# Dealing the tap sets of an attention stage's side work 3, 1, 1, 3, with shorter row weights and the exponential's bias on ScalarE

## The chip, the core and the metric

One core of one Trainium2 chip runs the whole program. The metric is device time in microseconds (us) of one execution. The engines in play are PE (TensorE, matmuls), DVE (VectorE), ACT (ScalarE), POOL (GpSimd, which here only issues DMAs) and SP (SyncE, which issues the others). Each engine works through its own list of instructions in order, and engines meet only at semaphores.

## What is computed

A chain of four residual convolution layers on an image batch of shape (2, 128, 64, 64): layer 0 is a deformable convolution, layer 1 a mixture of convolutions, layer 2 an attention, layer 3 a windowed attention. The change touches the kernel's attention, layer 2, whose core per image is

```python
att = jnp.einsum('bhnd,bhdm->bhnm', q, k) * SCALE
att = jnp.einsum('bhnm,gh->bgnm', att, w_th1) + b_th1[None, :, None, None]
att = jax.nn.softmax(att, axis=-1)
att = jnp.einsum('bhnm,gh->bgnm', att, w_th2) + b_th2[None, :, None, None]
net = jnp.einsum('bhnm,bhmd->bhnd', att, v)
```

with 8 heads, 4096 queries and 4096 keys. The kernel puts a second piece of work beside the attention of image 0: the last stage of layer 0 for image 1. That stage gathers, for each pixel and each of 74 taps, four corner values of 64 channels, weighs them, adds the four corners, multiplies by the tap's channel weights and adds up the taps.

## The kernel before

**The attention.** `attention` runs once for each image. Queries go in *blocks* of 16 (`QB`), which with 8 heads fill 128 partitions. Four blocks (`NJ`, counted j = 0 to 3) make a *group* of 64 queries, two groups (half 0 and half 1) a *pair*, and 32 pairs an image. The first pair is written out, 31 run in a hardware loop on each engine. For one block the 4096 keys go in four *chunks* of 1024, called c0 to c3 here:

- PE computes the scores of a chunk into one of two PSUM buffers (`score`, L1233, 6 matmuls).
- DVE takes each row's negated maximum over the chunk (`top`, L1427) and adds a constant to get the exponential's bias (L1428).
- ACT computes the exponential with that bias and the row's sum (`exps`, L1365). Only then may PE fill the same buffer with the scores two chunks later.
- When all four chunks are done, DVE computes the block's row weights (`weights`, L1440 to L1448): the factor of each chunk relative to the row's largest maximum (`row_top` L1433 on DVE, `factor` L1371 on ACT), the normaliser, and from both the matrices `mixw`, [128 x 128] for each chunk.
- PE multiplies the exponentials by `mixw`, which mixes the heads and transposes (`mix`, L1247), ACT copies the result out of PSUM (`copy_mix`, L1376), and at the end of a group PE multiplies it by the values (`weighted_values`, L1273).

The order is written out by hand. While block n is mixed, block n+1 is finished and block n+2 begun: in block n, PE does score c2 of n+1, mix, score c3 of n+1, mix, score c0 of n+2, mix, score c1 of n+2, mix. The values matmuls of a group are spread over its last block and the next group's first: blocks j = 0 and j = 3 hold 16 of the group's 32 value tiles each, blocks j = 1 and j = 2 none. ACT takes, in each quarter of a block, two copies and then one exponential.

DVE's order in block n is: `top` of c2, first half of tap set *a* (`weigh`, `join_corners`), `top` of c3, `row_top`, `queries` (the next block's queries, three operations), second half of *a* (`sum_taps`), in j = 1 also `rectify` of the last group, `weigh` of set *a*+1, `top` of c0, `weights`, rest of *a*+1, `top` of c1, in j = 1 also `add_x`. So each block takes two sets.

**The side work.** The 74 taps of a tile of 128 pixels are split into 16 sets: ten of 5 taps (0 to 9), six of 4 taps (10 to 15). A pair of the attention takes one tile. POOL gathers set after set into a ring of two buffers (`gather`): it waits until the set two before has been used (`patches_used`, released by `sum_taps` after its reduction, L1499), issues the load of the tap weights (L1188) and one indirect DMA for each tap (L1191). After set 1 it also loads the next tile's indices and weights, after set 13 two tiles for the end. DVE waits for the gather in `weigh` (L1480), joins corners (L1485, L1487), multiplies by the tap weights (L1493), sums over the taps (L1499) and adds (L1502). `finish_tile` (L1510) closes a tile one pair later, in half 0, j = 3.

Every DVE result that a later DVE instruction reads goes through `step.link`, which makes DVE wait for its own instruction before it goes on. The second image's attention is the same without side work.

## Time and profile before

| | us |
|---|---|
| median of 3 runs (17608.32 to 17621.34) | 17617.2 |
| the profiled execution's own time | 17619.92 |
| its span in the trace | 17618.3 |
| PE busy | 12220.7 (69%) |
| DVE busy | 10622.6 (60%) |
| POOL busy | 7620.4 (43%) |
| ACT busy | 5078.2 (29%) |

The shares are means over very different stages. The first 6.96 ms are layer 0, 1 and projections for image 0; then the attention of image 0 with the side work runs to about 12.2 ms; then layer 1 and the projections of image 1, its attention from about 12.6 to 17.1 ms, and layer 3. In the rows below, a number such as 9269.90 is a start time in us from the span's start, and what stands in brackets at a row's end is the idle time of the engine before it and what ended that.

### The profile page before, as it was taken

How to read it: one execution, taken by the hardware profiler on the slowest of the kernel's cores; microseconds unless marked ns; L12 is line 12 of the kernel's file. 1: busy time of each engine (PE TensorE's matmuls, PEld its weight loads, DVE VectorE, ACT ScalarE, POOL GpSimd, SP SyncE). 2: the span in 40 equal slices, each digit the busy share in tenths (PEclk: the TensorE clock that was granted, in tenths of full speed). 3: DMA queues.
4: the chain of work that ended last, by engine and by line, in shares of the span. 5: the costliest groups of instructions: out<-in, count | busy, mean ns of one | idle time of the engine just before them, and what ended most of it. 6: DMA issues, size and time to landing. Idle time of an engine off the chain costs nothing. (4 is left out here: it accounts for less than half of the span.)

```text
span 17618.3 us, 328700 instructions
## 1 busy us (share of the span) xinstructions
PE 12220.7 (69%) x123156; PEld 8685.8 (49%) x123156; DVE 10622.6 (60%) x18618; ACT 5078.2 (29%) x9372; POOL 7620.4 (43%) x7580
## 2 busy tenths in 40 slices
PE   2323231544444417998889888887899999999987
PEld 1000000311111103777777777775488888888866
DVE  3666666466666652778788778776244444444444
ACT  0000000000000001444444444443255555555542
POOL 3777777577777751555555555553000000000000
PEclk8666665766667758999999999998899999999999
DMA  5334333433333332233333333332200000000000
GB/s 150 103 103 123 103 103 103 115 98 99 99 99 100 100 101 91 77 81 81 80 81 81 80 80 82 82 80 84 70 3 3 3 3 3 3 3 3 3 29 23
DMA packets 654345, 1238.62 MB, mean 70 GB/s; under 512 B 334002, under 2 KB 373810, under 8 KB 649196
## 3 DMA queue, kind: packets, MB, share of 16 engines
q0 software_dynamic: 360960, 994.30, 20.4%
q1 hardware_dynamic: 244480, 206.85, 3.9%
q8 instruction: 1043, 17.09, 0.4%
q10 hardware_dynamic: 47488, 17.32, 0.4%
q14 instruction: 374, 3.06, 0.1%
HBM read 1135.97 MB, written 117.63 MB: 71 GB/s over the span
## 5 line engine op out<-in xcount | busy, mean ns | idle before, releaser
L1427 DVE TENSOR_REDUCE at_ntop<-at_p_s 128x1 f32<-128x1024 f32 x2060 | 2522.0, 1224 | 2919.1 <-PE at_p_s L1233 2808.5
L1247 PE MATMUL at_p_mix<-at_mixw,at_prob 128*128 128x128 f32 x32768 | 4143.3, 280 | 0.0
L1247 PEld LDWEIGHTS at_p_mix<-at_mixw,at_prob 128*128 128x128 f32 x32768 | 4001.2, 195 | 248.0 <-issue 18.8
L1376 ACT ACTIVATE at_att<-at_p_mix 128x512 f32<-128x512 f32 x4096 | 2413.5, 597 | 3950.1 <-PE at_p_mix L1247 3949.3
L1191 POOL DMA_INDIRECT at_G<-tab_b,at_idx x2368 | 2594.4, 1096 | 721.8 <-issue 721.8
L453 POOL DMA_INDIRECT db_G<-tab_b,db_idx x2368 | 2405.5, 1016 | 946.9 <-issue 888.9
L1233 PE MATMUL at_p_s<-at_ksb,at_qt_h 128*128 128x512 f16 x8240 | 2184.3, 389 | 571.5 <-ACT at_prob L1365 509.5
L1365 ACT ACTIVATE at_prob<-at_p_s,at_bias 128x1024 f32<-128x1024 f32 x2060 | 2288.0, 1111 | 981.1 <-DVE at_bias L1428 980.6
L453 POOL DMA_INDIRECT da_G<-tab_a,da_idx x2176 | 2193.9, 1008 | 705.0 <-issue 663.6
L1273 PEld LDWEIGHTS at_p_net<-at_att,at_vsb 128*64 128x64 f32 x65536 | 2012.5, 140 | 321.9 <-issue 321.8
L1273 PE MATMUL at_p_net<-at_att,at_vsb 128*64 128x64 f32 x65536 | 2118.0, 225 | 0.0
L1653 POOL MEMSET l_xp<- 128x9870 f32 x1 | 8.3, 8324 | 4578.7 <-POOLq L69 4578.7
L521 PE MATMUL da_pback<-da_ident,da_at 128*128 128x128 f32 x64 | 27.9, 436 | 2085.1 <-DVEq L642 2085.0
L1233 PEld LDWEIGHTS at_p_s<-at_ksb,at_qt_h 128*128 128x128 f16 x8240 | 796.5, 100 | 1154.1 <-ACT at_prob L1365 563.3
L479 PE MATMUL db_pconv<-db_img,db_wo 128*74 (+1 forms) x2940 | 1283.1, 598 | 10.2 <-ACT db_offs L537 10.1
L1233 PE MATMUL at_p_s<-at_ksb,at_qt_l 128*128 128x512 f16 x4120 | 1282.7, 394 | 0.0
L521 PE MATMUL db_pback<-db_ident,db_at 128*128 128x128 f32 x32 | 13.6, 425 | 1807.4 <-DVEq L642 1807.4
L619 DVE TENSOR_TENSOR da_G<-da_G,da_wtp 128x2304 f32<-128x2304 f32 (+1 forms) x256 | 619.7, 2421 | 812.2 <-DMA da_G<-tab_a,da_idx 752.4
L521 PEld LDWEIGHTS da_pback<-da_ident,da_at 128*128 128x128 f32 x64 | 11.0, 173 | 2093.1 <-DVEq L642 2092.0
L1188 POOL DMA_DIRECT2D at_tapw<-in_l_tap_b x512 | 290.4, 567 | 1506.2 <-DVEq L1500 1392.7
L619 DVE TENSOR_TENSOR db_G<-db_G,db_wtp 128x2048 f32<-128x2048 f32 (+1 forms) x288 | 675.8, 2346 | 389.4 <-DMA db_G<-tab_b,db_idx 335.6
L521 PEld LDWEIGHTS db_pback<-db_ident,db_at 128*128 128x128 f32 x32 | 5.5, 172 | 1812.9 <-DVEq L642 1812.6
(245 smaller groups left out, 12552.9 us busy)
## 6 DMA issues: line engine op xcount, KB each, us to landing
at_tapw<-in_l_tap_b POOLq DMA_DIRECT2D x320, 160.0 KB
db_G<-tab_b,db_idx POOLq DMA_INDIRECT x2368, 2.8
at_G<-tab_b,at_idx POOLq DMA_INDIRECT x2368
da_G<-tab_a,da_idx POOLq DMA_INDIRECT x2176, 2.8
at_tapw<-in_l_tap_b POOLq DMA_DIRECT2D x192, 128.0 KB
tab_b<-fimg SPq DMA_DIRECT2D x16, 1089.0 KB
xh<-gn_xout SPq DMA_DIRECT2D x8, 2048.0 KB, 6.3
v<-qkv_vs SPq DMA_DIRECT2D x16, 1024.0 KB, 4.6
```

The costliest lines, as they stand in the source:

```text
L453: nc.gpsimd.indirect_dma_start(G[:, g, k * 4 * HALF:(k + 1) * 4 * HALF], None, tables[half], bass.IndirectOffsetOnAxis(ap=idx[:, q, first ...
L479: last = nc.tensor.matmul(pconv[:, d, :], wo[:, t, d * T:(d + 1) * T], window(blk, t // KW, t % KW), start=t == 0, stop=t == KW * KW - 1)
L521: last = nc.tensor.transpose(pback[:, q * PT:(q + 1) * PT], at[:, q, :], ident[:, :])
L619: step.link(nc.vector.tensor_tensor(corners, corners, w, ALU.mult))
L1188: nc.gpsimd.dma_start(tapw[:, g % 2, 0:n, :], side["tap_w"][first:first + n, :].partition_broadcast(P)).then_inc(gathered[g % 2], 16)
L1191: nc.gpsimd.indirect_dma_start(G[:, g % 2, k * 4 * HALF:(k + 1) * 4 * HALF], None, side["tables"][half], bass.IndirectOffsetOnAxis(ap=idx[ ...
L1233: last = nc.tensor.matmul(p_s[:, c % 2, h * BLK:(h + 1) * BLK], queries[:, parity, :, :].rearrange("p h q -> p (h q)"), ksb[:, part, key:k ...
L1247: last = nc.tensor.matmul(p_mix[:, m % MIXB, t, :], prob[:, j % 2, keys:keys + PT], mixw[:, j % 2, keys // CH, :, :].rearrange("p h q -> p ...
L1273: last = nc.tensor.matmul(p_net[rows, h // 2, :], vsb[:, t, h, :], att[:, :, t, h, :], start=False, stop=t == KEYT - 1 and h >= HEADS - 2, ...
L1365: nc.scalar.activation(prob[:, parity, c * CH:(c + 1) * CH], p_s[:, c % 2, :], ACT.Exp, bias=bias[:, parity, c:c + 1], accum_out=zs[:, par ...
L1376: nc.scalar.activation(att[:, j, m * MB:(m + 1) * MB, :, :].rearrange("p t h q -> p (t h q)"), p_mix[:, m % MIXB, :, :].rearrange("p t k - ...
L1427: step.link(nc.vector.tensor_reduce(ntop[:, parity, c:c + 1], p_s[:, c % 2, :], AX.X, ALU.max, negate=True))
```

## The change

It has three parts.

1. The 8 sets of a group are dealt 3, 1, 1, 3 over its four blocks, where each block had 2 (`SETS_OF`). In a block with three sets the first stands where it stood; the second begins after `queries`, with its joins now before `top` of c0; after `weights` come the second's sum and the third's first half, then `top` of c1, then the third's sum.
2. The row weights are shorter: the subtraction that clipped the factors is gone, the floor goes into the last product, and the product of the head weights with the block's own-query mask is computed once, ahead of the loop (`head_w`).
3. DVE's `top` no longer adds the constant: it only takes the maximum, without waiting for its own result, and ACT computes the bias from it in an operation of its own ahead of each exponential, and waits for that result. `row_top` gets the wait that the reductions no longer have.

The core of the diff:

```diff
+            SETS_OF = ((0, 1, 2), (3,), (4,), (5, 6, 7))
...
             def exps(n, parity, c):
 
+                act.wait_ge(chunk_top, NCH * n + c + 1)
+                nc.scalar.activation(bias[:, parity, c:c + 1], ntop[:, parity, c:c + 1], ACT.Identity,
+                                     bias=b1s[:, 0:1]).then_inc(bias_ready, 1)
                 act.wait_ge(bias_ready, NCH * n + c + 1)
...
-                step.link(nc.vector.tensor_reduce(ntop[:, parity, c:c + 1], p_s[:, c % 2, :], AX.X, ALU.max, negate=True))
-                nc.vector.tensor_tensor(bias[:, parity, c:c + 1], ntop[:, parity, c:c + 1], b1s[:, 0:1],
-                                        ALU.add).then_inc(bias_ready, 1)
+                nc.vector.tensor_reduce(ntop[:, parity, c:c + 1], p_s[:, c % 2, :], AX.X, ALU.max,
+                                        negate=True).then_inc(chunk_top, 1)
...
+                dve.wait_ge(chunk_top, NCH * n + NCH)
                 step.link(nc.vector.tensor_reduce(ntop_all[:, :], ntop[:, parity, :], AX.X, ALU.min))
...
-                step.link(nc.vector.tensor_scalar(fac[:, :], fac[:, :], PROB_FLOOR, 0.0, ALU.subtract, ALU.max))
...
-                step.link(nc.vector.scalar_tensor_tensor(wz[:, :, :], fac[:, :].unsqueeze(2).to_broadcast([P, NCH, HEADS]),
-                                                         zt[:, 0:1], w2[:, :].unsqueeze(1).to_broadcast([P, NCH, HEADS]),
-                                                         ALU.mult, ALU.mult))
+                step.link(nc.vector.tensor_scalar(share[:, :], fac[:, :], PROB_FLOOR, zt[:, 0:1], ALU.subtract, ALU.mult))
```

What the dealing makes of DVE's order is seen in the program's list. In the first pair of image 0, block j = 0, from the second set's `weigh` (it writes `at_G` from `at_wts`) to the block's last `top`, DVE has before:

```order
L1480 TENSOR_TENSOR at_G<-at_G,at_wts 128x1280
L1427 TENSOR_REDUCE at_ntop<-at_p_s 128x1
L1428 TENSOR_TENSOR at_bias<-at_ntop,at_b1s 128x1
L1440 TENSOR_SCALAR at_fac<-at_fac 128x4
L1441 TENSOR_TENSOR at_z<-at_fac,at_zs 128x4
L1442 TENSOR_REDUCE at_zt<-at_z 128x1
L1443 RECIPROCAL at_zt<-at_zt 128x1
L1444 SCALAR_TENSOR_TENSOR at_wz<-at_fac,at_zt,at_w 128x32
L1448 TENSOR_TENSOR at_mixw<-at_own_query,at_wz 128x512
L1485 TENSOR_TENSOR at_G<-at_G 128x5x128
L1487 TENSOR_TENSOR at_G<-at_G 128x5x64
```

and in the changed kernel, from the same block's `top` of c0 (L1434 is now the reduction, L1484 `weigh`, L1452 the product for `mixw`):

```order
L1434 TENSOR_REDUCE at_ntop<-at_p_s 128x1
L1447 TENSOR_TENSOR at_z<-at_fac,at_zs 128x4
L1448 TENSOR_REDUCE at_zt<-at_z 128x1
L1449 RECIPROCAL at_zt<-at_zt 128x1
L1450 TENSOR_SCALAR at_share<-at_fac,at_zt 128x4
L1452 TENSOR_TENSOR at_mixw<-at_head_w,at_share 128x512
L1497 TENSOR_TENSOR at_G<-at_G,at_tapw 128x5x64
L1503 TENSOR_REDUCE at_part<-at_G 128x64
L1506 TENSOR_TENSOR at_at<-at_at,at_part 128x64
L1484 TENSOR_TENSOR at_G<-at_G,at_wts 128x1280
L1489 TENSOR_TENSOR at_G<-at_G 128x5x128
L1491 TENSOR_TENSOR at_G<-at_G 128x5x64
```

The second set's joins have moved ahead of `top` of c0, and behind the weights stand its sum and the first half of a third set; `top` of c1 comes after these.

On ACT, in the first pair of either image, two quarters of a block (each two copies, the bias, the exponential) read now:

```order
L1383 ACTIVATE at_att<-at_p_mix 128x512 x2
L1369 ACTIVATE at_bias<-at_ntop,at_b1s 128x1
L1372 ACTIVATE at_prob,at_zs<-at_p_s,at_bias 128x1024
L1383 ACTIVATE at_att<-at_p_mix 128x512 x2
L1369 ACTIVATE at_bias<-at_ntop,at_b1s 128x1
L1372 ACTIVATE at_prob,at_zs<-at_p_s,at_bias 128x1024
```

The operation on L1369 is new, and stands directly ahead of the exponential that reads it. On PE, POOL and SP no instruction is added, removed or moved.

## Rows read from the trace of the kernel before

**Rows 1.** Windows, 30 pairs either image: length; busy PE, PEld, DVE, ACT, POOL; clock; DMA.

```profile
7178.20:12007.80 4829.60, 4317.53 (x52531) 3467.12 (x52530) 3864.90 (x7381) 2226.51 (x4112) 2778.74 (x2821) 0.96 0.31 81
12820.40:16972.20 4151.80, 4083.83 (x52442) 3337.80 (x52444) 1957.36 (x4501) 2244.20 (x4082) 0.00 (x0) 0.99 0.02 3
```

**Rows 2.** Timeline of DVE, image 0: `top` of c2 of five blocks, from j = 0.

```profile
9269.90 1.22 DVE L1427 TENSOR_REDUCE at_ntop<-at_p_s 128x1 f32<-128x1024 f32 x1 [6.40 <-PE at_p_s L1233]
...
9290.83 1.23 DVE L1427 TENSOR_REDUCE at_ntop<-at_p_s 128x1 f32<-128x1024 f32 x1 [1.51 <-PE at_p_s L1233]
...
9310.21 1.22 DVE L1427 TENSOR_REDUCE at_ntop<-at_p_s 128x1 f32<-128x1024 f32 x1 [0.32 <-DVE at_xg L1467]
...
9328.80 1.22 DVE L1427 TENSOR_REDUCE at_ntop<-at_p_s 128x1 f32<-128x1024 f32 x1
...
9349.83 1.23 DVE L1427 TENSOR_REDUCE at_ntop<-at_p_s 128x1 f32<-128x1024 f32 x1 [2.29 <-PE at_p_s L1233]
```

**Rows 3.** The same of image 1, `top` of c2 of j = 1, 2, 3, 0.

```profile
16577.95 1.22 DVE L1427 TENSOR_REDUCE at_ntop<-at_p_s 128x1 f32<-128x1024 f32 x1 [1.66 <-PE at_p_s L1233]
...
16591.10 1.23 DVE L1427 TENSOR_REDUCE at_ntop<-at_p_s 128x1 f32<-128x1024 f32 x1 [1.42 <-PE at_p_s L1233]
...
16603.42 1.23 DVE L1427 TENSOR_REDUCE at_ntop<-at_p_s 128x1 f32<-128x1024 f32 x1 [1.66 <-PE at_p_s L1233]
...
16624.67 1.22 DVE L1427 TENSOR_REDUCE at_ntop<-at_p_s 128x1 f32<-128x1024 f32 x1 [4.81 <-PE at_p_s L1233]
```

**Rows 4.** Timeline of DVE, image 0, steps of blocks j = 1 and j = 2.

```profile
9299.62 0.48 DVE L1460 SCALAR_TENSOR_TENSOR at_relu<-at_p_net,at_unscale,at_b2v 128x256 f32<-128x256 f32 x1
...
9300.46 1.47 DVE L1480 TENSOR_TENSOR at_G<-at_G,at_wts 128x1280 f32<-128x1280 f32 x1
...
9311.69 1.49 DVE L1480 TENSOR_TENSOR at_G<-at_G,at_wts 128x1280 f32<-128x1280 f32 x1
...
9314.69 1.23 DVE L1427 TENSOR_REDUCE at_ntop<-at_p_s 128x1 f32<-128x1024 f32 x1
...
9317.41 0.49 DVE L1493 TENSOR_TENSOR at_G<-at_G,at_tapw 128x320 f32<-128x320 f32 x1
9317.94 0.72 DVE L1499 TENSOR_REDUCE at_part<-at_G 128x64 f32<-128x320 f32 x1
...
9319.94 1.49 DVE L1480 TENSOR_TENSOR at_G<-at_G,at_wts 128x1280 f32<-128x1280 f32 x1 [0.91 <-DMA at_G<-tab_b,at_idx]
9321.58 1.23 DVE L1427 TENSOR_REDUCE at_ntop<-at_p_s 128x1 f32<-128x1024 f32 x1
...
9322.92 0.17 DVE L1440 TENSOR_SCALAR at_fac<-at_fac 128x4 f32<-128x4 f32 x1
...
9323.99 0.69 DVE L1448 TENSOR_TENSOR at_mixw<-at_own_query,at_wz 128x512 f32<-128x512 f32 x1
9324.60 0.82 DVE L1485 TENSOR_TENSOR at_G<-at_G 128x640 f32<-128x640 f32 x1
```

**Rows 5.** Timeline of POOL, same stretch: set 5's last indirect DMA, set 6's start.

```profile
9316.94 0.95 POOL L1191 DMA_INDIRECT at_G<-tab_b,at_idx  x1 [0.30 <-issue]
9319.32 0.57 POOL L1188 DMA_DIRECT2D at_tapw<-in_l_tap_b  x1 [1.43 <-DVEq L1500]
9320.20 2.07 POOL L1191 DMA_INDIRECT at_G<-tab_b,at_idx  x1 [0.31 <-issue]
```

**Rows 6.** POOL's gather by line, 30 pairs of image 0 (busy, mean ns, idle before).

```profile
L1191 POOL DMA_INDIRECT at_G<-tab_b,at_idx x2221 | 2437.3, 1097 | 677.0 <-issue 677.0
```

**Rows 7.** The tile `at_G`: `weigh`, shortest, median and longest ns.

```profile
L1480 DVE TENSOR_TENSOR at_G<-at_G,at_wts x512: 1204/1491/1494, 6982.2 to 12152.2; 128x1280 f32<-128x1280 f32 x107, 128x1024 f32<-128x1024 f32 x64
```

**Rows 8.** Timeline of ACT, image 1, block j = 2: a copy.

```profile
16595.07 0.60 ACT L1376 ACTIVATE at_att<-at_p_mix 128x512 f32<-128x512 f32 x1 [0.49 <-PE at_p_mix L1247]
```

**Rows 9.** The line of the factor: shortest, median and longest ns of one.

```profile
L1371 ACT ACTIVATE at_fac<-at_ntop,at_ntop_all x514: 284/294/298, 6974.0 to 17096.3; 128x4 f32<-128x4 f32 x172
```

**Rows 10.** Timeline of layer 1: a table load on ACT.

```profile
12204.83 1.28 ACT L781 ACT_TABLE_LOAD   x1 [10.65 <-PEq L69]
```

More of the change, by code:

```diff
@@ L1083, in attention @@
         q_loaded, q_used, x_loaded, stored = r.sem("q_loaded"), r.sem("q_used"), r.sem("x_loaded"), r.sem("stored")
-        qt_ready, s_done, bias_ready, exp_done = (r.sem(n) for n in ("qt_ready", "s_done", "bias_ready", "exp_done"))
+        qt_ready, s_done, chunk_top, bias_ready, exp_done = (
+            r.sem(n) for n in ("qt_ready", "s_done", "chunk_top", "bias_ready", "exp_done"))
         top_ready, fac_ready, mixw_ready = (r.sem(n) for n in ("top_ready", "fac_ready", "mixw_ready"))
@@ L1426, in top, with row_top @@
                 dve.wait_ge(s_done, NCH * n + c + 1)
-                step.link(nc.vector.tensor_reduce(ntop[:, parity, c:c + 1], p_s[:, c % 2, :], AX.X, ALU.max, negate=True))
-                nc.vector.tensor_tensor(bias[:, parity, c:c + 1], ntop[:, parity, c:c + 1], b1s[:, 0:1],
-                                        ALU.add).then_inc(bias_ready, 1)
-            def row_top(parity, step):
+                nc.vector.tensor_reduce(ntop[:, parity, c:c + 1], p_s[:, c % 2, :], AX.X, ALU.max,
+                                        negate=True).then_inc(chunk_top, 1)
+            def row_top(n, parity, step):
+                dve.wait_ge(chunk_top, NCH * n + NCH)
                 step.link(nc.vector.tensor_reduce(ntop_all[:, :], ntop[:, parity, :], AX.X, ALU.min))
@@ L1443, in weights @@
                 step.link(nc.vector.reciprocal(zt[:, :], zt[:, :]))
[L1444 to L1449 removed]
+                step.link(nc.vector.tensor_scalar(share[:, :], fac[:, :], PROB_FLOOR, zt[:, 0:1], ALU.subtract, ALU.mult))
+                table = head_w[:, :, :].rearrange("p h q -> p (h q)").unsqueeze(1).to_broadcast([P, NCH, P])
+                nc.vector.tensor_tensor(mixw[:, parity, :, :, :].rearrange("p c h q -> p c (h q)"), table,
+                                        share[:, :].unsqueeze(2).to_broadcast([P, NCH, P]), ALU.mult).then_inc(mixw_ready, 1)
             def share_of_bias(step):
@@ L1526, in _ @@
             step.link(nc.vector.tensor_scalar(w2[:, :], w2[:, :], wscale[:, 0:1], None, ALU.mult))
+            step.link(nc.vector.tensor_tensor(head_w[:, :, :], own_query[:, :, :],
+                                              w2[:, :].unsqueeze(2).to_broadcast([P, HEADS, QB]), ALU.mult))
             nc.vector.memset(ones[:, :], 1.0)
@@ L1540, in _ @@
             queries(q0[:, 2 * QB:3 * QB], 0, step)
-            row_top(0, step)
+            row_top(0, 0, step)
             weights(0, 0, step)
@@ L1552, in pair @@
                         n = grp * NJ + j
-                        a = 2 * (half * NJ + j)
+                        sets = [8 * half + k for k in SETS_OF[j]] if side else []
                         top(n + 1, (j + 1) % 2, 2, step)
                         if side:
-                            weigh(i, a, step)
-                            join_corners(a, step)
+                            weigh(i, sets[0], step)
+                            join_corners(sets[0], step)
                         top(n + 1, (j + 1) % 2, 3, step)
-                        row_top((j + 1) % 2, step)
+                        row_top(n + 1, (j + 1) % 2, step)
                         if j == 0:
@@ L1563, in pair @@
                         if side:
-                            sum_taps(i, a, step)
+                            sum_taps(i, sets[0], step)
                         if j == 1 and not first:
                             rectify(grp - 1, step)
-                        if side:
-                            weigh(i, a + 1, step)
+                        if side and len(sets) > 1:
+                            weigh(i, sets[1], step)
+                            join_corners(sets[1], step)
                         top(n + 2, j % 2, 0, step)
                         weights(n + 1, (j + 1) % 2, step)
-                        if side:
-                            join_corners(a + 1, step)
-                            sum_taps(i, a + 1, step)
+                        if side and len(sets) > 1:
+                            sum_taps(i, sets[1], step)
+                            weigh(i, sets[2], step)
+                            join_corners(sets[2], step)
                         top(n + 2, j % 2, 1, step)
+                        if side and len(sets) > 1:
+                            sum_taps(i, sets[2], step)
                         if j == 1 and not first:
```

8 lines of the change are left out of this document (3 added, 5 removed).

## The prediction

> **What bounds the kernel now.** I first read the windows over 30 pairs of either attention [rows 1]. Image 1's pair takes 4151.8/30 = 138.4 us with PE busy 98% of it at a clock of 0.99: PE sets the end, and less DVE work gives nothing there. Image 0's pair takes 4829.6/30 = 161.0 us, PE busy 89%. The PE work is the same, so the side work costs 22.6 us a pair, 32 x 22.6 = 723 us in all. That is what the change can win at most. DVE is busy 80% there, which as a mean hides the limit, so next come the block times [rows 2, 3]. From `top` of c2 to the next block's, image 0 takes 20.9 (j = 0), 19.4, 18.6, 21.0 us. Image 1 takes 13.15 (j = 1), 12.3, 21.25, and about 20.8 for j = 0 (j = 0 with a pair's edge is what is left of 138.4). So j = 0 and j = 3, which hold the values matmuls, cost the same in both images, and the loss lies in j = 1 and j = 2, which I call dense: 6.2 us each in half 0.
>
> Is it DVE that paces the dense blocks? From steps [rows 4]: `top` with the bias add takes 1.34 us from its start to the next operation's, up to 1.48 ahead of a `weigh` (9310.21 [rows 2] to 9311.69); `weigh` and joins of 5 taps 3.0 (9311.69 to 9314.69); `row_top` and `queries` 2.72 - 1.34 = 1.38; `weights` 1.68; the second half of a set 2.53 less the wait of 0.91, 1.62, say 1.7 with its register work. Block j = 2 is 4 x 1.4 + 1.38 + 1.68 + 2 x 4.7 = 18.1, and with the wait 19.0, against 18.6 measured; j = 1 adds `rectify` 0.84 and `add_x` some 0.6 and makes 19.5 against 19.4. The sum holds to 0.4: dense blocks are DVE's, and the other two PE's.
>
> **The change, part by part.** *Shorter DVE work.* `top` loses the bias add. The reduction is busy 1.22, and an operation that waits for nothing lets the next begin about 0.08 before its end (the `mixw` product is busy 0.69, the next starts 0.61 later [rows 4]), so it costs 1.14 to 1.26; I take 1.2. `weights` loses the clipping (0.17 busy, 0.2 with its step), and a product over 32 values becomes one over 4 (some 0.08, an estimate): 1.4. The `mixw` product keeps its 512 elements: nothing. A block without sets falls from 8.7 to 4 x 1.2 + 1.38 + 1.4 = 7.6. One product ahead of the loop adds 0.3 once.
>
> The row speaks for a gain from dropping the link: linked operations start after their predecessor's end, unlinked ones before it. The Trainium skill, VectorE: DVE Perf Modes, section The DRAIN you can't avoid, says the opposite: the pipeline's flush cannot be skipped by leaving out semaphores. By it a `top` would cost 1.26, a pair's 32 some 2 us more, and the time would be some 60 us longer than my sum.
>
> *The bias on ACT.* No row of before has this operation. The nearest is the factor, also one activation with a bias column, 0.29 [rows 9]; below it lies nothing, if it ran wholly in idle time. In a dense block of image 1 ACT has 0.49 idle ahead of a copy in each quarter of 3.08 [rows 8, 3], so 0.29 and a short wait for its own result fit; the quarter with the factor has 0.2 left, and the next three pay it back. In image 0 the quarters are longer. From the maximum to the exponential it replaces an add of 0.16, which puts about 0.2 on the path where PE waits for DVE. I charge image 1 nothing. If the wait on its own result were 0.66, which POOL takes from DVE's reduction to its own start (9318.66 to 9319.32 [rows 4, 5]), the step would be 0.95 and the cover gone: a rival below.
>
> *The dealing.* A set of 5 costs DVE 4.7; one of 4 about 0.81 of it (1.204 to 1.491 [rows 7]), 3.9. New DVE loads by block, half 0: 21.7, 13.7, 12.3, 21.7, against PE's 20.9, 13.15, 12.3, 21.25; in half 1 21, 12.9, 11.5 and, with `finish_tile`, about 20. If nothing waited, a pair would be near PE's 138.4. But three things wait.
>
> First, in j = 0 DVE gets c3 only after 5 of 16 value tiles: (21.25 - 12.32) x 5/16 + 3.08 = 5.9 us after c2, and is through with its first half set at 4.2. It idles 1.7.
>
> Second, the gather ring. A set may be fetched when the set two before is used: 0.66 from the reduction's end to POOL's start, then 0.57 + 5 x (1.10 + 0.30) = 7.6 us of issuing [rows 5, 6], then 2.05 from the last issue's end (9317.89) to the `weigh` that waited for it (9319.94). A round is 10.3 us (8.9 for 4 taps), and POOL takes sets no faster than one in 8.0. With two sets a block this just fits (one wait of 0.91 [rows 4]). With three, DVE does in the meantime only 3.0 + 1.2 + 1.4 + 1.7 = 7.3, and must wait 2 to 3 us for each third set, ahead of `top` of c1.
>
> Third, what is late there stands in front of the dense block: its c3 scores need that `top`'s exponential, and its DVE load has no room to catch up.
>
> I went through DVE's list of a pair with these steps. Half 0, from `top` of c2 of j = 0: c3 5.9, first set used 9.7, `weigh` of the second done by 13.2, c0 14.4, weights 15.8, second set used 17.0 and done 17.5. The third set, asked for at 9.7, is there at 20.0: wait 2.5. Its half done 23.0, c1 24.2, block done 25.9 (PE alone: 20.9). Block j = 1: `top` 27.1, set 3 there at 28.0 (POOL was with set 2 until 18.0): wait 0.9; c3 32.2, set done 35.3, `rectify` 36.1, c0 37.3, `weights` 38.7, c1 and `add_x` 40.5. Block j = 2, no wait: 12.3, and 0.3 (an estimate) for PE's next scores, 53.1, where before it was 9328.80 - 9269.90 = 58.9 [rows 2]. Block j = 3: set 6 is in time, set 7 asked for at 61.2 is there at 71.4, wait 2.5, block done 77.3; PE had the next scores at 74.4. Half 1 begins 3 us late with POOL just behind: waits of 0.9, 0.7, 0.4 in j = 0 and 1.6 in j = 1, j = 3 reached at 126.9. There DVE has room; PE needs 21.25 and the pair's edge, 138.4 - 2 x (13.15 + 12.3 + 21.25) - 2 x 20.9 = 3.1. The pair ends at 151.2.
>
> So a pair falls from 161.0 to 151.2. Sum: 32 x 9.8 = 314 us off the profiled execution's 17619.9 gives 17306; the median is 2.7 below it, which gives 17303, say 17305. A gather issue of 0.95 instead of 1.10 makes a round 0.75 shorter, and seven of the waits shrink: up to 4 us a pair, 17180. One of 1.25 does the reverse, 17430.
>
> That last end has a row: an indirect DMA issued at 9320.20 took 2.07 while `weigh` ran from 9319.94 to 9321.43; one beside no such operation 0.95 [rows 4, 5]. Three sets in a block put more of `weigh` beside POOL's issues. The Trainium skill, GPSIMD Engine Reference, section Key points, says that GpSimd shares its SBUF interfaces with VectorE and contends with instructions that read two SBUF inputs, as `weigh` does; the trace agrees with this one pair of rows. By that rule the denser dealing slows the gather that it waits for, which is the 17430 end.
>
> **Rivals.** (a) *The gather keeps up*, since issues are short where DVE waits. Without the nine waits a pair is some 142 us: 161.0 - 142.2 = 18.8, x 32 = 600, 17015; halfway there 17160. For it: POOL is busy only 58% of image 0's window. Against: the ring asks for a round in 7.3 us, and 10.3 are measured. (b) *The burst is worse*: issues beyond 1.25, or the late `top` stalls PE more than DVE; 17440 to 17580. (c) *Slower: ACT becomes the bound of the dense blocks.* Place: L1369 ahead of each exponential. It decides from the point where the step takes more than 0.49. At 1.3 us (a table load's 1.28 [rows 10] or a slow wait on its own result) each of image 1's 8 x 64 dense quarters grows by 0.8, 410 us, and image 0's dense blocks become 15.9 (4 x (2.6 + 1.3) + 0.3) instead of some 14, 200 us: 17305 + 610 = 17915. Against: the copies and exponentials alternate in the trace without loads, and the new list has none between them. At 0.95 it would cost 236 in image 1 and some 70 in image 0, 17610: the case of no change. (d) *It does not do what it says*: the dense blocks stay at 19 because their lateness only moved from sets to waits. My j = 1 is 19.6 by the clock of its own scores, so half of this is in the forecast; fully so, the time is within 0.2%.
>
> **How the numbers follow.** Forecast (17180 to 17440) 0.66; (a) 0.12; (b) 0.10; within 0.2% of before (about what a measurement of this kernel can tell from no change: 17582 to 17652), by (c) at 0.95 or (d), 0.05; slower, (c), 0.07. Faster: 0.88. The range leaves out the far half of (a), the far end of (b), and both last cases: 17140 to 17480.
>
> **What would show it.** Image 1's pair stays at 138.4. Image 0's pair is near 151. `weigh` waits for the DMA on `at_G` for some 9 us a pair, above all third sets; before, such waits were rare. Blocks j = 1 of half 0 stay near 19, j = 2 falls to near 12.5, j = 0 and j = 3 stay near 21. ACT has no table load in the loop and the new step takes about 0.3. The forecast is wrong if those gather waits are not there, or if image 1 grows.

## The result and the profile after

The changed kernel takes 17483.2 us, the median of 4 runs (17474.1 to 17501.5), against 17617.2: a ratio of 0.993, 95% interval 0.9918 to 0.9942. It is faster by 134 us. The forecast was 17305 with a range of 17140 to 17480, so the sign was right, the gain was under half of the 312 forecast, and the time lies just outside the range.

The windows of the kernel after, 30 pairs of image 0 and of image 1 (length; busy PE, PEld, DVE, ACT, POOL; clock; DMA), answer to [rows 1]:

```profile
7170.51:11878.85 4708.34, 4279.89 (x52609) 3452.45 (x52610) 3659.95 (x6180) 2524.14 (x5072) 2755.63 (x2825) 0.95 0.32 83
12690.58:16829.92 4139.34, 4076.61 (x52442) 3334.80 (x52444) 1775.03 (x3300) 2520.59 (x5042) 0.00 (x0) 1.00 0.01 3
```

A pair of image 0 is 4708.34/30 = 156.9 us, where it was 161.0 and 151.2 was forecast. A pair of image 1 is 138.0, as forecast. DVE lost 6.8 us of work a pair in image 0 (3864.90 to 3659.95), and 4.0 of these came out as time.

DVE's `top` of c2 at the start of the blocks j = 0, 1, 2, 3 of half 0, and of half 1's first, after; they answer to [rows 2]:

```profile
9213.38 1.23 DVE L1434 TENSOR_REDUCE at_ntop<-at_p_s 128x1 f32<-128x1024 f32 x1 [4.75 <-issue]
...
9237.51 1.22 DVE L1434 TENSOR_REDUCE at_ntop<-at_p_s 128x1 f32<-128x1024 f32 x1
...
9255.91 1.23 DVE L1434 TENSOR_REDUCE at_ntop<-at_p_s 128x1 f32<-128x1024 f32 x1 [1.70 <-PE at_p_s L1237]
...
9268.74 1.22 DVE L1434 TENSOR_REDUCE at_ntop<-at_p_s 128x1 f32<-128x1024 f32 x1 [0.50 <-PE at_p_s L1237]
...
9293.52 1.23 DVE L1434 TENSOR_REDUCE at_ntop<-at_p_s 128x1 f32<-128x1024 f32 x1
```

The blocks last 24.1, 18.4, 12.8 and 24.8 us, where the forecast's list of DVE's work had 25.9, 14.6, 12.6 and 24.2. Over 30 pairs the means are 24.8, 17.4, 12.8, 25.8: against the list j = 0 is 1.1 too short, j = 2 0.2, j = 3 1.6 and j = 1 2.8 too long.

Two rows of the waits (who waits, for whom; us in total, times, longest), whole program, after:

```profile
DVE at_G L1484 <- DMA at_G<-tab_b,at_idx: 358.2, 208, 4.6
...
PE at_p_net L1285 <- DVE at_relu L1466: 101.4, 56, 4.4
```

and the same two of the kernel before:

```profile
PE at_p_net L1281 <- DVE at_relu L1462: 98.7, 65, 1.9
...
DVE at_G L1480 <- DMA at_G<-tab_b,at_idx: 25.5, 29, 0.9
```

The gather waits are the new ones that the forecast announced: 11.2 us a pair. The other row is PE's `project` waiting for DVE's `rectify`. Its total is nearly the same before and after, but the longest wait has gone from 1.9 to 4.4 us. Before, it is 1.85 us in half 0 and 1.22 in half 1 of every pair of the loop; after, it is 0.3 to 4.4 in half 0, 2.5 on the mean, and 0.6 on the mean in half 1. The forecast had no term for it.

What that wait does in j = 1 of half 0 is seen in one block, with one of the eight longest waits of the loop's 31 pairs. On DVE, after (the sum of the single set, then `rectify`, L1464 and L1466, then `top` of c0; the last row is `top` of c1):

```profile
9246.81 0.23 DVE L1506 TENSOR_TENSOR at_at<-at_at,at_part 128x64 f32<-128x64 f32 x1
9247.36 0.48 DVE L1464 SCALAR_TENSOR_TENSOR at_relu<-at_p_net,at_unscale,at_b2v 128x256 f32<-128x256 f32 x1 [0.33 <-DVE at_at L1506]
9247.88 0.29 DVE L1466 TENSOR_SCALAR at_relu<-at_relu 128x256 f32<-128x256 f32 x1
...
9252.79 1.22 DVE L1434 TENSOR_REDUCE at_ntop<-at_p_s 128x1 f32<-128x1024 f32 x1 [2.04 <-PE at_p_s L1237]
```

On PE, the same block (scores of c0, `project`, scores of c1, four and two matmuls):

```profile
9240.59 1.03 PE L1237 MATMUL at_p_s<-at_ksb,at_qt_h 128*128 128x512 f16 x4
...
9248.23 1.97 PE L1285 MATMUL at_p_net<-at_relu,at_wp 128*128 128x64 f32 x8 [4.40 <-DVE at_relu L1466]
...
9249.98 1.91 PE L1237 MATMUL at_p_s<-at_ksb,at_qt_h 128*128 128x512 f16 x4
...
9251.69 1.06 PE L1237 MATMUL at_p_s<-at_ksb,at_qt_l 128*128 128x512 f16 x2
```

The scores of c1 stand behind `project` in PE's queue. The exponential of c3, which gives their buffer free, ran from 9244.43 to 9245.54; they began at 9249.98, 4.4 us later. And PE, which had done nothing for 4.4 us, came back at half its clock, as the windows of this block show (columns as above; the clock is the last number but two):

```profile
9240.00:9243.80 3.80, 3.80 (x29) 3.01 (x27) 3.60 (x4) 1.38 (x4) 3.21 (x2) 1.00 0.31 88
9243.80:9248.20 4.40, 0.03 (x1) 0.00 (x0) 3.46 (x11) 2.83 (x7) 1.96 (x2) 0.74 0.31 91
9248.20:9252.00 3.80, 3.77 (x13) 2.52 (x14) 2.42 (x6) 1.50 (x3) 2.30 (x3) 0.50 0.25 49
```

At a granted 0.50 (the lower of the two levels, 1.2 GHz) the four and two score matmuls took 1.91 and 1.06 us in place of 1.03 and 0.59, and `project` 1.97 where 1.10 is seen in an undisturbed block. Then DVE waits for PE: 2.04 us ahead of `top` of c1, and 1.70 ahead of the next block's `top` of c2 (9255.91); over 30 pairs the means are 1.1 and 2.1.

How long this block lasts goes with the time at which `project` starts and with the clock, and not with the length of the wait. In seven of the 31 pairs `project` starts 9.5 us after `top` of c2 and the clock is 1.00 from the wait on: the block takes 15.0 to 15.1 us, after waits of 0.3 to 3.2. In the other 24 `project` starts 10.6 to 10.7 us after that `top`. In three of these the clock stays at 1.00, and the block takes 16.1 to 16.2; in 21 it is 0.50 for a part of the time up to the block's end, and the block takes 17.8 to 19.2, 18.4 on the mean. Two blocks in which `project` starts at 10.6 us, after waits of 2.95 and 2.86 us, last 16.1 and 19.0 us. Their windows from the start of `project` on:

```profile
8779.30:8783.10 3.80, 3.80 (x29) 3.19 (x30) 3.66 (x8) 1.98 (x4) 2.33 (x3) 1.00 0.26 55
10656.40:10660.20 3.80, 3.79 (x13) 2.52 (x14) 2.40 (x6) 1.50 (x3) 2.32 (x3) 0.50 0.25 54
```

### The profile page after: what moved, and what is told of

It reads as the page before. It is cut to its first block and busy times, and to the rows that moved or that the text cites. A ratio compares the mean times of both kernels' runs of the same rounds, so it can differ in the third digit from the quotient of the medians.

```text
span 17472.8 us, 325676 instructions
## 1 busy us (share of the span) xinstructions
PE 12174.2 (70%) x123156; PEld 8665.5 (50%) x123156; DVE 10210.2 (58%) x16046; ACT 5693.0 (33%) x11432; POOL 7595.3 (43%) x7580
## 5 line engine op out<-in xcount | busy, mean ns | idle before, releaser
L1434 DVE TENSOR_REDUCE at_ntop<-at_p_s 128x1 f32<-128x1024 f32 x2060 | 2519.6, 1223 | 2934.0 <-PE at_p_s L1237 2738.2
L1195 POOL DMA_INDIRECT at_G<-tab_b,at_idx x2368 | 2568.8, 1085 | 721.4 <-issue 711.9
L479 PE MATMUL db_pconv<-db_img,db_wo 128*74 (+1 forms) x2940 | 1281.8, 597 | 10.2 <-ACT db_offs L537 10.1
L521 PE MATMUL db_pback<-db_ident,db_at 128*128 128x128 f32 x32 | 13.6, 425 | 1806.3 <-DVEq L642 1806.3
L1484 DVE TENSOR_TENSOR at_G<-at_G,at_wts 128x1280 f32<-128x1280 f32 (+1 forms) x512 | 710.7, 1388 | 385.2 <-DMA at_G<-tab_b,at_idx 358.2
```

The costliest lines, as they stand in the source:

```text
L479: last = nc.tensor.matmul(pconv[:, d, :], wo[:, t, d * T:(d + 1) * T], window(blk, t // KW, t % KW), start=t == 0, stop=t == KW * KW - 1)
L521: last = nc.tensor.transpose(pback[:, q * PT:(q + 1) * PT], at[:, q, :], ident[:, :])
L1195: nc.gpsimd.indirect_dma_start(G[:, g % 2, k * 4 * HALF:(k + 1) * 4 * HALF], None, side["tables"][half], bass.IndirectOffsetOnAxis(ap=idx[ ...
L1434: nc.vector.tensor_reduce(ntop[:, parity, c:c + 1], p_s[:, c % 2, :], AX.X, ALU.max, negate=True).then_inc(chunk_top, 1)
L1484: step.link(nc.vector.tensor_tensor(corners, corners, mine.unsqueeze(2).to_broadcast([P, 4 * n, HALF]), ALU.mult))
```

## Experiments

Two theories stood at the start. **Theory 1**: what the forecast missed is mostly this wait, that is the place of `rectify` on DVE and of `project` on PE. **Theory 2**: the gather ring of two buffers alone sets image 0's pair, and what is won elsewhere is lost in the next wait for a set. The table gives the medians, the ratios to the kernel before on the same chip, and the means over the pairs of the loop from each trace: image 0's pair, its eight blocks from `top` of c2 to `top` of c2, and DVE's idle time ahead of `weigh` a pair.

| kernel | us | ratio (95%) | pair | half 0: j = 0 to 3 | half 1: j = 0 to 3 | idle |
|---|---|---|---|---|---|---|
| before | 17617.2 | | 161.0 | 21.6 19.4 18.5 21.1 | 20.8 18.1 16.8 24.8 | 2.3 |
| changed | 17483.2 | 0.9930 (0.9918 to 0.9942) | 156.9 | 24.8 17.4 12.8 25.8 | 23.3 14.6 12.3 26.0 | 12.1 |
| `rect_early` | 17394.1 | 0.9868 (0.9851 to 0.9884) | 154.0 | 26.6 14.3 12.8 25.9 | 23.3 14.0 12.3 24.8 | 11.5 |
| `project_late` | 17408.1 | 0.9881 (0.9865 to 0.9898) | 154.2 | 25.3 14.7 12.8 25.8 | 23.2 13.9 12.3 26.1 | 12.1 |
| `release_early` | 17307.3 | 0.9825 (0.9809 to 0.9842) | 150.8 | 24.1 17.1 13.0 22.7 | 21.8 14.2 12.3 25.6 | 1.9 |
| `release_rect` | 17113.0 | 0.9710 (0.9694 to 0.9726) | 145.1 | 24.0 13.9 13.0 22.9 | 21.6 13.1 12.3 24.3 | 1.9 |
| `release_rect_sum` | 17070.0 | 0.9687 (0.9671 to 0.9703) | 143.4 | 22.3 13.7 13.0 23.0 | 21.6 13.0 12.3 24.5 | 2.4 |
| `best_finish` | 17063.1 | 0.9692 (0.9676 to 0.9709) | 143.4 | 22.3 13.7 13.0 22.5 | 21.7 13.6 12.4 24.3 | 2.5 |
| `bias_only` | 17575.4 | 0.9971 (0.9962 to 0.9981) | 160.0 | 22.1 18.5 17.8 21.5 | 20.8 17.6 16.0 25.7 | 2.9 |
| `two_each` | 17529.8 | 0.9948 (0.9931 to 0.9964) | 158.0 | 21.3 18.6 17.6 22.0 | 20.8 17.1 15.9 24.8 | 2.9 |
| `deal_only` | 17611.3 | 0.9996 (0.9986 to 1.0005) | 160.1 | 25.2 17.3 13.6 26.1 | 23.7 16.3 12.7 25.3 | 10.1 |
| `two_release_rect` | 17517.5 | 0.9949 (0.9932 to 0.9966) | 158.0 | 21.3 19.0 18.2 21.4 | 20.8 17.6 16.0 23.9 | 3.1 |

The kernel before had medians of 17623.7, 17624.3 and 17602.4 in the three sets of runs; where kernels of different sets are compared below, their ratios decide. Image 1's pair is 138.0 to 138.4 in all of them.

**`rect_early`: `rectify` sooner on DVE.** The changed kernel with this edit, in DVE's order of a block:

```diff
                         top(n + 1, (j + 1) % 2, 2, step)
+                        if j == 1 and not first:
+                            rectify(grp - 1, step)
...
                             sum_taps(i, sets[0], step)
-                        if j == 1 and not first:
-                            rectify(grp - 1, step)
```

> The changed kernel with one edit: rectify of the last group stands directly behind top of c2 in j = 1, where DVE then waits for set 3 anyway, and no longer behind the sum of the single set. Theory 1 (PE's project, which stands ahead of the scores of c1 in PE's queue, is held 4.4 us a pair by rectify, and this is what the forecast missed most): that wait falls below 0.5 us, block j = 1 of half 0 falls from 17.4 to 14.5-15.5 us, the pair from 157.0 to 154.0 +- 0.7, the time from 17483 to 17390 +- 25. Rival (the gather ring alone sets the pair; time won in j = 1 comes back as a longer wait for a later set): the pair stays at 156.5 to 157, the time at 17470 to 17490, and the waits for sets 6 and 7 grow by some 2.5 us.

Measured: 17394.1 us, pair 154.0, j = 1 of half 0 14.3. DVE and then PE in a block j = 1 of this kernel, first DVE's `top` of c2, `rectify` and `weigh`, and the next block's `top` of c2:

```profile
9214.89 1.23 DVE L1434 TENSOR_REDUCE at_ntop<-at_p_s 128x1 f32<-128x1024 f32 x1
9216.03 0.48 DVE L1464 SCALAR_TENSOR_TENSOR at_relu<-at_p_net,at_unscale,at_b2v 128x256 f32<-128x256 f32 x1
9216.54 0.29 DVE L1466 TENSOR_SCALAR at_relu<-at_relu 128x256 f32<-128x256 f32 x1
9217.24 1.49 DVE L1484 TENSOR_TENSOR at_G<-at_G,at_wts 128x1280 f32<-128x1280 f32 x1 [0.41 <-DMA at_G<-tab_b,at_idx]
...
9229.30 1.23 DVE L1434 TENSOR_REDUCE at_ntop<-at_p_s 128x1 f32<-128x1024 f32 x1 [0.35 <-PE at_p_s L1237]
```

```profile
9222.51 1.00 PE L1285 MATMUL at_p_net<-at_relu,at_wp 128*128 128x64 f32 x8
9223.35 1.03 PE L1237 MATMUL at_p_s<-at_ksb,at_qt_h 128*128 128x512 f16 x4
9224.21 0.59 PE L1237 MATMUL at_p_s<-at_ksb,at_qt_l 128*128 128x512 f16 x2
```

`project` waits for nothing, the scores follow it at full speed, and most of `rectify`'s 0.8 us costs DVE nothing, since it lies ahead of the wait for set 3, which shrinks from 0.8 to 0.3 us on the mean. The waits for sets 6 and 7 stay as they were (0.35 and 3.8 us, before the edit 0.35 and 3.7). Theory 1 gave these numbers, and theory 2, by which the time would stay, falls for this part of the loss: 0.62% or some 90 to 110 us. The 4.4 us that it names are the longest wait and not the mean. Nor does the gain lie in that block alone: j = 1 of half 0 gives 3.1 us, j = 1 of half 1 0.6 and the pair's last block 1.2, and the pair's first block takes 1.8 back.

**`project_late`: the other end of the same wait.** DVE's order untouched, on PE:

```diff
-                    if j == 1 and not first:
-                        project(grp - 1)
                     score(n + 2, j % 2, 1)
+                    if j == 1 and not first:
+                        project(grp - 1)
```

> The changed kernel with DVE's order untouched; on PE project stands behind the scores of c1 in j = 1 instead of ahead of them. Theory 1 (what costs is the place in PE's queue, ahead of scores whose buffer is free): the scores of c1 go out 2 us sooner, project still waits some 2.5 us for rectify, the pair falls by 1.4 to 2.6 us to 154.4-155.6, the time to 17400-17440; less than with rectify moved, since rectify still takes 0.8 us of DVE in a block that has no room. Rival (DVE's lateness alone costs): the pair stays at 156.5-157, the time at 17470-17490.

Measured: 17408.1 us, pair 154.2, j = 1 14.7. The PE of one such block:

```profile
9220.62 1.04 PE L1237 MATMUL at_p_s<-at_ksb,at_qt_h 128*128 128x512 f16 x4 [0.30 <-ACT at_prob L1372]
9221.50 0.59 PE L1237 MATMUL at_p_s<-at_ksb,at_qt_l 128*128 128x512 f16 x2
9223.17 1.10 PE L1285 MATMUL at_p_net<-at_relu,at_wp 128*128 128x64 f32 x8 [1.08 <-DVE at_relu L1466]
```

The scores now go out 0.30 us after PE is free, when their exponential is done. `project` still waits, 1.08 us, and the clock is 1.00 over this block's second half; in none of the 31 pairs is it lower between the wait and the block's end. The gain is nearly that of `rect_early` though `rectify` is as late as in the changed kernel. So most of the cost is not that `project` is late, but that it stands ahead of scores that could run.

**`release_early`: the buffers given back sooner.** The second join writes to a tile of its own:

```diff
-                step.link(nc.vector.tensor_tensor(pair[:, :, 0:HALF], pair[:, :, 0:HALF], pair[:, :, HALF:2 * HALF], ALU.add))
+                step.link(nc.vector.tensor_tensor(joined[:, 0:n, :], pair[:, :, 0:HALF], pair[:, :, HALF:2 * HALF], ALU.add))
+                dve.sem_inc(patches_used[g % 2], 1)
...
-                step.link(nc.vector.tensor_tensor(pair[:, :, 0:HALF], pair[:, :, 0:HALF], tapw[:, g % 2, 0:n, :], ALU.mult))
+                step.link(nc.vector.tensor_tensor(joined[:, 0:n, :], joined[:, 0:n, :], tapw[:, g % 2, 0:n, :], ALU.mult))
+                dve.sem_inc(taps_used[g % 2], 1)
...
-                dve.sem_inc(patches_used[g % 2], 1)
```

The reduction reads `joined`, and POOL issues the load of the tap weights behind the gathers and after `taps_used`.

> The changed kernel with a gather buffer given back sooner: the second join writes to a tile of its own, so POOL may refill the buffer right after it and not only after the sum over the taps; the tap weights' load stands behind the gathers and has its own release. (The product of head weights and mask is written over the mask, to make room.) DVE's work is the same. Theory (the ring of two buffers makes the waits for sets 2, 7, 10 and 15): DVE's gather waits fall from 12.0 us a pair below 4, blocks j = 0 from 25.0 and 23.2 to 21.5-23, j = 3 of half 0 from 25.8 to 22-23.5, the pair from 157.0 to 148-152, the time to 17160-17330. Rival (the waits come from slow landings and from issues lengthened beside weigh, not from the asking): waits stay above 8 us a pair, the time above 17420.

Measured: 17307.3 us, pair 150.8, DVE's idle time ahead of `weigh` 1.9 us a pair. Waits of this kernel over 30 pairs of image 0:

```profile
POOL at_G L1195 <- DVEq L1496: 950.0, 239, 10.7
...
PE at_p_net L1289 <- DVE at_relu L1470: 167.8, 60, 3.4
```

No row of DVE waiting for the gather is left among the large ones; it is POOL that waits for DVE's release (L1496), and `project` waits longer than ever. The ring of two buffers made the gather waits, as the forecast had it. Two things are in this edit, since the load of the tap weights, 0.57 us of POOL ahead of a set's gathers [rows 5], now stands behind them; which share is whose was not tried. The rival, slow landings and long issues, would have left them above 8 us.

**`release_rect`: both.** The two edits above together.

> Both edits together: the early release and rectify directly behind top of c2. With the release alone DVE's gather waits are down to 1.9 us a pair, but the pair is still at 150.8, and PE waits 2.2 us for rectify in j = 1. Theory 1 (project blocks the scores behind it): j = 1 of half 0 falls from 17.1 to 14.0-14.7 us, the pair to 148.0 +- 0.8, the time from 17307 to 17215 +- 30. Rival (with the ring out of the way DVE's own load sets half 0, 37.6 us of sets and 4 x 7.6 against 67.6 of PE, so a reordering moves nothing): the pair stays within 0.7 of 150.8, the time at 17285-17310.

Measured: 17113.0 us, pair 145.1. Both theories expected too little: `rectify` moved is worth 5.8 us a pair here and 2.9 without the release. The block times show where: j = 1 of half 0 gives 3.2, but j = 1 of half 1 gives 1.2 and the pair's last block 1.3, since with the ring out of the way `project` was also late in half 1 (60 waits in 30 pairs, 3.4 us each in half 0 and 2.2 in half 1). In `release_early` the clock falls to 0.50 behind this wait in half 0 of all 31 pairs, in `release_rect` in none. Why the last block gave 1.3 was not tried apart.

**`release_rect_sum`: the first set's sum ahead of c3.** In blocks of three sets:

```diff
+                        if side and len(sets) > 1:
+                            sum_taps(i, sets[0], step)
                         top(n + 1, (j + 1) % 2, 3, step)
...
-                        if side:
+                        if side and len(sets) == 1:
                             sum_taps(i, sets[0], step)
```

> The same, and in blocks of three sets the first set's sum stands ahead of top of c3, where DVE waits for PE's scores since the values matmuls stand before them, and no longer behind queries. Theory (DVE idles 1.5 us ahead of c3 in j = 0 and j = 3, because its first half set is done before the scores): j = 0 of half 0 falls from 24.1 to 22.7-23.2, j = 0 of half 1 from 21.8 to 21.0-21.5, j = 3 by 0 to 0.8; the pair falls 1.5 to 3 us below the kernel without this edit, the time by 50 to 95. Rival (top of c3 now comes late, and with it the exponential that PE's scores of c1 wait for): the pair is the same or 1 us longer.

Measured: 17070.0 us, pair 143.4. The gain lies where the theory has it, in j = 0 of half 0 (24.0 to 22.3), but j = 0 of half 1 and the blocks j = 3 gave nothing. The idle time ahead of c3 that the forecast worked out for j = 0 (1.7 us) is there in half 0 alone: 0.8 us on the mean in the changed kernel and 2.2 in `release_rect`, against 0.1 and 0.2 in the three other blocks of three sets. Windows over 30 pairs of image 0:

```profile
7174.26:11476.94 4302.68, 4115.39 (x52531) 3340.78 (x52530) 3653.80 (x6180) 2507.87 (x5072) 2698.86 (x2824) 1.00 0.34 91
```

PE is busy 96% of them at a clock of 1.00. DVE's work is that of the changed kernel (3653.80 against 3659.95), and the pair is 13.5 us shorter.

**`best_finish`: `finish_tile` elsewhere.**

```diff
-                        if side and later_pair and half == 0 and j == 3:
+                        if side and later_pair and half == 1 and j == 1:
                             finish_tile(i - 1, step)
```

> The fastest kernel so far (release, rectify and sum moved) with finish_tile in half 1, j = 1, in place of half 0, j = 3, where it lies on DVE's path for 0.65 us. If DVE sets that block: j = 3 of half 0 falls from 23.0 by 0.5-0.7, and half 1, j = 1, whose sets have 4 taps, grows by less than 0.3; pair -0.3 to -0.6, time 17050-17062. Rival (the tile is stored later, POOL waits for it ahead of sets 14 and 15 and these come late): the pair grows by up to 2 us, time up to 17130.

Measured: 17063.1 us, pair 143.4: no difference. Block j = 3 of half 0 loses the 0.5 us, and j = 1 of half 1 takes 0.6. This and `release_rect_sum` are the fastest kernels of the study, 3.1% below before and some 2.4% below the changed one.

**`bias_only` and `two_each`: the parts without the dealing.** The first is the kernel before with the third part of the change alone:

```diff
+                act.wait_ge(chunk_top, NCH * n + c + 1)
+                nc.scalar.activation(bias[:, parity, c:c + 1], ntop[:, parity, c:c + 1], ACT.Identity,
+                                     bias=b1s[:, 0:1]).then_inc(bias_ready, 1)
...
-                step.link(nc.vector.tensor_reduce(ntop[:, parity, c:c + 1], p_s[:, c % 2, :], AX.X, ALU.max, negate=True))
-                nc.vector.tensor_tensor(bias[:, parity, c:c + 1], ntop[:, parity, c:c + 1], b1s[:, 0:1],
-                                        ALU.add).then_inc(bias_ready, 1)
+                nc.vector.tensor_reduce(ntop[:, parity, c:c + 1], p_s[:, c % 2, :], AX.X, ALU.max,
+                                        negate=True).then_inc(chunk_top, 1)
```

> The kernel before with the third part of the change alone: the bias by ACT, top unlinked. By the steps of the prediction it takes 4 x 0.2 us from each of the four dense blocks: pair 161.0 - 2.9 (the gain seen with two sets in each block was 3.0 with the shorter weights, which would then give some 0.6-0.9): 158.3-158.9, time 17617 - 75 = 17540 +- 20. Rival (the way over ACT lengthens the path from maximum to exponential by as much as DVE saves, and the shorter weights make the gain): pair 160.2-161, time 17590-17620.

The second is the changed kernel with the old order of two sets in each block:

```diff
-            SETS_OF = ((0, 1, 2), (3,), (4,), (5, 6, 7))
+            SETS_OF = ((0, 1), (2, 3), (4, 5), (6, 7))
```

> The changed kernel with the dealing undone: two sets in each block in the old order, with the shorter weights and ACT's bias kept. By the steps of the prediction each of the four dense blocks loses 1.1 us (8.7 to 7.6 us of DVE work that is no set): pair 161.0 - 4.4 = 156.6, time 17617 - 140 = 17477, so that the dealing would be worth nothing as it stands. Rival 1 (the shorter steps are worth little without the dealing, since the gather's round or PE takes the place): pair 159.5 to 161, time 17570 to 17617, and the dealing makes nearly all of the 134 us. Image 1 stays at 138.0 either way.

Measured: 17575.4 us (pair 160.0) and 17529.8 us (pair 158.0). Either lies between its theory and its rival. In `bias_only` the four dense blocks do shrink by 0.85, 0.7, 0.5 and 0.75 us, 2.8 of the 2.9 expected, but the other four take 1.8 back, j = 0 and j = 3 of half 0 0.5 and 0.4 of it, the pair's last block 0.9. By the ratios the shorter weights are worth another 0.23%, some 40 us or 1.3 us a pair; the two traces differ by 2.0, since the profiled execution of `bias_only` was the slowest of its ten (17592.7).

**`deal_only`: the dealing without the parts.** The kernel before with the dealing and its new order:

```diff
+            SETS_OF = ((0, 1, 2), (3,), (4,), (5, 6, 7))
...
-                        a = 2 * (half * NJ + j)
+                        sets = [8 * half + k for k in SETS_OF[j]] if side else []
```

> The kernel before with the dealing alone (old weights, bias added on DVE). If the dealing carries the gain: pair near 158, time 17500 to 17540. If the three parts need each other, since a block of three sets has 1.1 us more of DVE work that the gather waits cover only in part, and project is held longer still in j = 1: pair 160 to 164, time 17590 to 17720, no gain or slower.

Measured: 17611.3 us, 0.9996 (0.9986 to 1.0005): nothing. The dense blocks fall to 17.3, 13.6, 16.3 and 12.7, and j = 0 and j = 3 rise to 25.2, 26.1, 23.7 and 25.3. `project` waits 140.6 us in this kernel, up to 4.4 at a time.

**`two_release_rect`: the two edits without the dealing.** `release_rect` with the `SETS_OF` and the order of `two_each`.

> The kernel of the early release with rectify moved, but with two sets in each block again: what the dealing is worth once the ring and PE's project no longer hold it. Theory (the dealing was right, and only these two gave its gain back; with two sets the dense blocks stay DVE's at 4 x 1.15 + 1.4 + 1.4 + 9.4 = 16.8 us and 15.3 in half 1, against 13.2 and 12.3 of PE): pair 153-156, so the dealing is worth 8 to 11 us a pair or 250 to 350 us here, where it was worth 46 without the two edits; time 17370-17460. Rival (the two edits are worth the same with either dealing, 370 us): time 17160-17200.

Measured: 17517.5 us, 0.9949, pair 158.0. The theory's direction holds, with more than it said: with two sets in each block the two edits are worth nothing (0.9948 without them), with the dealing 2.2%. Or the other way about: the dealing is worth 0.2% as it was made (the intervals of `two_each` and of the changed kernel overlap), and 2.4%, some 400 us, once `project` and the ring let go. The dense blocks of half 0 take 19.0 and 18.2 us in this kernel where DVE's steps add up to 16.8, and it is not PE that DVE waits for there: in j = 1 it is busy for 16.8, and the rest is short gaps between its own operations; in j = 2 it is busy for 15.5 and waits 1.35 for the load of the tap weights, which the early release has put behind the gathers. So with two sets that edit brings a wait of its own; an early release without that move was not tried.

## Why the prediction was wrong

**What held.** Image 1's pair did not grow. ACT's new step is what the factor's row gave, 0.29:

```profile
L1369 ACT ACTIVATE at_bias<-at_ntop,at_b1s x2060: 283/285/297, 6956.4 to 16964.2; 128x1 f32<-128x1 f32 x188
```

The exponential starts 0.33 after it (9235.91 to 9236.24 in one quarter), so the slow wait on its own result, the condition of the slower rival (c), does not occur. `top` costs 1.14 from its start to the next operation's, as these rows of DVE after show, where the forecast took 1.2:

```profile
9197.95 1.23 DVE L1434 TENSOR_REDUCE at_ntop<-at_p_s 128x1 f32<-128x1024 f32 x1
9199.09 0.15 DVE L1447 TENSOR_TENSOR at_z<-at_fac,at_zs 128x4 f32<-128x4 f32 x1
```

By the sentence that the forecast took from the Trainium skill's page VectorE: DVE Perf Modes, section The DRAIN you can't avoid, nothing would be gained by leaving out a wait on the own result; the same section also says that a next operation which is not held starts earlier. These two rows, with the next operation starting 0.09 before the end of the one ahead, agree with the second sentence and not with the first. `weights` took 1.45 (forecast 1.4).

**The gather waits** were forecast with their places: sets 2, 3, 7, 8, 9, 10 and 11 with 2.5, 0.9, 2.5, 0.9, 0.7, 0.4 and 1.6 us, together 9.5. Measured are 2.6, 0.8, 3.7, 0.0, 0.8, 1.5 and 0.2, together 9.7, and 1.5 for set 15 in a block that has room. The issues beside the denser `weigh` did not get longer on the mean: this group of 30 pairs answers to [rows 6], with 1085 ns against 1097:

```profile
L1195 POOL DMA_INDIRECT at_G<-tab_b,at_idx x2224 | 2412.6, 1085 | 677.5 <-issue 668.0 <-DVEq L1504 9.4
```

So the low and the high end of the range, which hung on the issue's price, were the wrong unknown. The Trainium skill's rule on the shared SBUF interfaces (GPSIMD Engine Reference, section Key points) would have given the 17430 end; single issues of 2.1 us are there, but their mean did not move, and the time came out near that end for another reason.

**The step that failed** is the list of DVE's work for j = 1 of half 0: "`rectify` 36.1, c0 37.3, `weights` 38.7, c1 and `add_x` 40.5". It takes DVE from `top` of c0 to that of c1 as if the scores were there. It has no entry for PE's `project`, which waits for `rectify` and stands ahead of these scores. `rectify` itself is hardly later than it was: its result is there 9.8 us after `top` of c2 before (9290.83 [rows 2] to the end of `project`'s wait at 9300.59) and 10.7 after (9237.51 to 9248.23), 10.4 on the mean of the 31 pairs:

```profile
9300.59 1.10 PE L1281 MATMUL at_p_net<-at_relu,at_wp 128*128 128x64 f32 x8 [1.86 <-DVE at_relu L1462]
```

Nor does PE reach `project` sooner on the mean: 7.9 us after that `top` in both kernels, though 6.3 in the block shown. What changed is what DVE has to do in the meantime: in the old order DVE had a whole set's first half, `top` of c0, `weights` and a second half to do before it wanted the scores of c1, 7.6 us of work by [rows 4]. In the new order `top` of c0 and `weights` stand there, 2.6 us, and DVE stands idle. What PE does at the lower clock behind the wait comes on top: without the wait the block lasts 14.3 us (`rect_early`), with it 17.4, and of these 3.1 us some 1.6 go with the clock (an estimate: 18.4 less 16.1, in 21 of 31 pairs). The wait was in the trace of before, 98.7 us in 65 waits at 1.9 at most, with the block's bound elsewhere; `two_each` against `two_release_rect` shows that taking it away, together with the early release, was worth nothing in that order, and `rect_early` that it is worth 2.9 us a pair in the new one. That is half of the 5.7 us by which the pair was missed. The forecast's sentence that blocks j = 1 "stay near 19" does not agree with its own list, which gives 14.6; 17.4 came out, and 14.3 without the wait.

**The other half** is less certain. It lies in j = 3 of half 0, 1.6 us longer than the list, and in the pair's last block, 26.0 against the 24.3 that the list leaves for it (126.9 to 151.2). In j = 3, set 7 was 1.2 us later than forecast (3.7 against 2.5). From POOL's last issue to the `weigh` that waits, sets 2, 9, 10 and 15 take 1.9 to 2.1 us as a rule, and set 7 3.2 on the mean. Where that happens a 16 KB packet of an instruction queue (q8) runs at the same time. Set 10 of two pairs, from the end of POOL's last issue to `weigh`; first DVE's row and the DMA queues of a slow one:

```profile
8685.74 1.23 DVE L1484 TENSOR_TENSOR at_G<-at_G,at_wts 128x1024 f32<-128x1024 f32 x1 [2.53 <-DMA at_G<-tab_b,at_idx]
```

```profile
q0 software_dynamic: 79, 0.23, 31.5%
q8 instruction: 1, 0.02, 2.4%
```

and the same of the next pair's:

```profile
8840.52 1.23 DVE L1484 TENSOR_TENSOR at_G<-at_G,at_wts 128x1024 f32<-128x1024 f32 x1 [1.18 <-DMA at_G<-tab_b,at_idx]
```

```profile
q0 software_dynamic: 48, 0.13, 24.6%
```

The stretches are 3.24 and 1.89 us (issue ends 8682.50 and 8838.63). Over the waits for sets 2, 7, 9, 10 and 15 in the loop's 31 pairs, a q8 packet began within 1.95 us of the issue's end 41 times, and 25 of these took over 2.7 us; none of the 114 others did. Set 7 has such a packet in every pair, so 31 of the 41 are its own, and 18 of these are slow. This goes together; that the packet is the cause was not tried, since where these packets fall can't be moved alone. `release_early` shows only that the delay no longer costs when the set is asked for sooner.

The rest: `finish_tile` was put in half 1 by the forecast and stands in half 0, j = 3; `best_finish` shows 0.5 us for it in that block, and none in the pair. And the pair's last block ends with a stretch at the start of the next pair in which DVE's `top` waits 4.75 us, in the end for nothing that the trace shows (9213.38, "issue"). Its scores were done at 9211.21:

```profile
9210.62 0.59 PE L1237 MATMUL at_p_s<-at_ksb,at_qt_l 128*128 128x512 f16 x2
```

Over the loop's 31 pairs DVE starts 1.7 us after these scores on the mean, where it starts 0.04 after them in every pair of the kernel before and of `release_early`, and 0.2 in `rect_early`. The list did not have this; why DVE is late there, and how much of the last block's 1.7 us it makes, is open.

Two slips of the forecast's working change little: 0.81 of 4.7 is 3.8 and not 3.9, and rival (a) speaks of nine waits where the list has seven.

**The rivals.** The time lies in the stretch of (b), and its second condition, PE held longer than DVE by something late on DVE, is what happened in j = 1, though by `rectify` and not by a `top`. Rival (a), no gather waits and a pair of 142, was the price of the dealing only with the order around `project` mended: without the waits the pair was 150.8, with `rectify` moved 145.1, with the sum moved 143.4.

## What to carry to other kernels

When work is moved so that one engine's list gets shorter, look in that list for every result on which another engine's queue waits, and see what stands behind the waiting instruction. A wait that costs nothing in the old order, because the engine that is bound has work in hand, can cost its length and more in the new one, when the clock of the waiting engine falls; here its row in the waits had nearly the same total either way, so ask of each such row what would be late if the bound block became short. And where a dealing runs into a ring of buffers, look for the last reader that truly needs the buffer before asking for a third buffer: giving it back after the join in place of after the sum took 12 us of waits a pair down to 2.
